# Key, value and fold products of a decoder kernel as row tiles, with their places and the value bias moved

## The chip, the cores and the metric

One Trainium2 chip. The program runs on all 8 NeuronCores, each with two of the 16 batches and without any exchange between them. The metric is the device time of the slowest core in microseconds. The engines are PE (TensorE), DVE (VectorE), ACT (ScalarE), POOL (GpSimd) and SP (SyncE, here only for DMA).

## The reference

Four blocks work one after another on x (16, 56, 128), each added to it. The context ctx_512 is (16, 1500, 64).

```python
x = x + L0_xattn(layernorm(x), ctx_512, ...)   # masked self attention, then cross attention, 16 heads of 32
x = x + L0_ffn(layernorm(x), ...)              # 8 experts, two best weighted
x = x + L1_xattn(layernorm(x), ctx_512, ...)   # cross attention, 16 heads of 8, keys and values from ctx_512
x = x + L1_ffn(layernorm(x), ...)              # 8 experts, the best one
```

The key and value products of the second cross attention, which the change touches, are

```python
kh = (k @ Wk + bk)   # k = v = ctx_512: (16, 1500, 64) @ (64, 128)
vh = (v @ Wv + bv)
scores = einsum('bhqd,bhkd->bhqk', qh, kh) * scale; out = einsum('bhqk,bhkd->bhqd', softmax(scores), vh)
```

In the first one the query and key weights are multiplied ("folded") into one matrix per head, `wq[h] @ wk[h].T`, over the 32 channels of a head, so that the raw normalised context serves as keys and as values.

## The kernel before

Everything is float32, or its replicated form fp32r where exact sums of a high and a low part are used. PE's order is written out by hand in `@block.tensor`, and so are those of ACT, DVE and POOL; engines meet at semaphores. PSUM has 8 banks, and each producer is given banks by hand.

**Phases.** Self attention with its projections, a feed-forward part (`ff1`), the first cross attention (`xa0`, layer `xl0`, a `FoldedLayer`), its feed-forward part (`ff2`), the first mixture (`moe0`), the second cross attention (`xa1`, layer `xl1`), the second mixture (`moe1`). Between them stand layer norms: DVE takes statistics and writes XA, POOL gives the reciprocal deviation (L185), PE transposes XA (L191), ACT copies it to xnT (L198, L200).

**A cross attention** has 4 units of 8 heads, each with 3 steps of 4 tiles of 125 keys. Per tile PE computes scores (L1015 and L1016 in the first, L1208 in the second), a maxima product over 500 keys for the next unit (L674), and per step the values (L1022, L1222). DVE reduces the maxima (L815), ACT takes the exponential (L782). The first unit's maxima come ahead of the steps: four groups of three products (L655) and four DVE reductions (L805), then a transpose (L688).

**Background jobs.** `Background` has 18 jobs in the order `kkkkyyykkyyyvvvvvv`. `bg.pe(pe, n)`, `bg.act(act, n)` and `bg.dve(dve, n)` issue the next n of them on an engine. A k job computes 500 keys of one batch for the second cross attention (L516, copied by ACT at L537). A v job computes 500 values, four products into one bank (L520, copied at L541). A y job transposes 500 normalised context rows for the first one: eight products of 64 columns, two side by side (L527), copied by ACT to YH (L543, the high part); DVE writes the low part to YLM (L552). ctxT holds both batches' context channels, 64 partitions each, and the weights `wk1[u]`, `wv1[u]` have zeros in the other batch's 64 rows. `pe_bank_free` makes PE wait until the last job on a bank has been read.

**The fold** (`pe_fold`, L906) is four products of 128 rows and 512 columns. Its right side WKM holds each head's weights in its own 32 rows and zeros in the others. ACT copies each result (`act_fold`, L921). The value bias (`pe_aside`, L914, `act_value_bias`, L925) is four products of 64 rows with one column.

**Fillers.** `K.keep_clock(bank, n)` (L117) issues n products of 128 x 128 whose result nobody reads.

In a trace every f32 product stands as two PE instructions, so `x16` at L527 is one y job and `x10` at L117 is five fillers.

Of the kernel before, what the change touches and what calls it, by code (L numbers as in the profile page):

```python
# [9 lines left out]
F32 = mybir.dt.float32  # L10
# [15 lines left out]
TT = 125  # L26
# [221 lines left out]
class Hidden:  # L248


    BANKS = (4, 2)

# [205 lines left out]
class Background:  # L458
# [8 lines left out]
    BANKS = {"k": (1, 6, 0, 1, 0, 1), "y": (1, 0, 4, 2, 2, 2), "v": (3, 5, 3, 7, 7, 7)}  # L467
# [38 lines left out]

    def pe(self, pe, n):
        nc, ps = self.K.nc, self.K.ps
        for k, kind, i in self.take("pe", n):
            bank = self.bank(k)  # L510
            self.pe_bank_free(pe, k)
            if kind == "k":
                if i == 0:
                    pe.wait_ge(*self.ctxT_loaded)
                u, at = i // NKC, KC * (i % NKC)
                last = nc.tensor.matmul(ps[:, bank, 0:KC], self.wk1[u], self.ctxT[:, at:at + KC], start=True, stop=True)  # L516
            elif kind == "v":
                u, at = i // NKC, KC * (i % NKC)
                for j in range(4):
                    last = nc.tensor.matmul(ps[0:TT, bank, CH * j:CH * j + CH],  # L520
                                            self.ctxT[:, at + TT * j:at + TT * j + TT], self.wv1[u],
                                            start=True, stop=True, skip_group_check=True)
            else:
                pe.wait_ge(self.y_scaled[i // NKC], 1 if i // NKC else i + 1)
                for j in range(4):
                    for r in (slice(0, 64), slice(64, 128)):
                        last = nc.tensor.matmul(ps[r, bank, TT * j:TT * j + TT], self.K.ytw[:, 4 * i + j, :],  # L527
                                                self.K.ident[0:TT, 0:TT], start=True, stop=True, skip_group_check=True)
            last.then_inc(self.mm_done, 1)

    def act(self, act, n):
        nc, ps, K = self.K.nc, self.K.ps, self.K
        for k, kind, i in self.take("act", n):
            bank = self.bank(k)
            act.wait_ge(self.mm_done, k + 1)
            if kind == "k":
                ins = nc.scalar.activation(K.KL[:, KC * i:KC * i + KC].bitcast(F32), ps[:, bank, 0:KC], ACT.Identity, bias=self.bk)  # L537
            elif kind == "v":
                act.wait_ge(*self.v1_free)
                n = 512 // PAIR_W  # L540
# [74 lines left out]
class CrossAttention:  # L615
# [154 lines left out]
    def act(self, act):  # L770
        nc, K = self.K.nc, self.K
        for st in range(STEPS):
            w, k = divmod(st, UNIT_STEPS)
            for i in range(STEP_T):
# [11 lines left out]
                if st == 0 and i == 0:  # L786
                    self.layer.act_value_bias(act)
# [56 lines left out]
    def dve(self, dve, o):  # L844
        for st in range(STEPS):
# [4 lines left out]
            for i in range(STEP_T):  # L850
# [10 lines left out]
                for _ in range(self.jobs_at.count((st, i, 0)) + self.jobs_at.count((st, i, 1))):  # L861
                    self.bg.dve(dve, 1)
# [4 lines left out]
class FoldedLayer:  # L867
# [14 lines left out]
    Q_BANKS, VB_BANK, O_BANKS, M_BANKS = (6, 7), 5, (0, 1), (5, 3, 2, 5)  # L882

    def __init__(self, K, WQT, WKM, w_loaded, xT, x_ready, wv, wv_last, wv_loaded, lny_g, lny_g_last, lny_b, oT, m_done, filled,
# [7 lines left out]
        self.m_done, self.m_copied = m_done, s("fold_m_copied")  # L892
# [7 lines left out]
    def pe_fold(self, pe, chunks):  # L900
        nc, ps = self.K.nc, self.K.ps
        pe.wait_ge(*self.w_loaded)
        for c in chunks:
            if c == 3:
                pe.wait_ge(self.m_copied, 1)
# [12 lines left out]
    def act_fold(self, act, chunks):  # L918
        for c in chunks:
            act.wait_ge(self.m_done, c + 1)  # L920
            self.K.nc.scalar.copy(self.K.M[c], self.K.ps[:, self.M_BANKS[c], :]).then_inc(self.m_copied, 1)  # L921
# [18 lines left out]
    def values_ready(self, w):  # L940
        return [(self.ones_ready, self.unit(w)[0] + 1)]
# [145 lines left out]
class StackedLayer:  # L1087
# [83 lines left out]
    def dve_early(self, dve, o):  # L1171
        pass

    def act_value_bias(self, act):
        pass
# [221 lines left out]
def build(nc, d, out, K):  # L1397
# [70 lines left out]
    vec_ready, m_done = s("vec_ready"), s("fold_m_done")  # L1468
    fold_read = (m_done, 4)
# [20 lines left out]
    n_y, n_keys, n_first = bg.ORDER.rindex("y") + 1, bg.ORDER.rindex("k") + 1, bg.after("y", NKC)  # L1490
    xl0 = FoldedLayer(K, chunks(fold[:, 0:512]), fold[:, 512:].rearrange("p (c n) -> p c n", c=4), (fold_loaded, 16),
                      xnT[:, :], ln_x2.outs_done[0], A2[0], wv_last, (a2_loaded, 32), col("a2_lny_g"), col("a2_lny_g_last"), col("a2_lny_b"),
                      oT[:, :, :], m_done, [(ylm_filled, 1), (qm_cleared, 1)], (bg.high_done, n_y), (bg.low_done, bg.lows[n_y]),
                      [(bg.mm_done, bg.after("y", NKC)), (bg.mm_done, bg.after("y", 2 * NKC))])
    xa0 = CrossAttention(K, "xa0", 32 ** -0.5, xl0, bg, ((0, 2, 0), (1, 1, 0), (1, 1, 1)))
# [22 lines left out]
    with nc.Block() as block:  # L1518
# [90 lines left out]
        def _(pe):  # L1609
# [8 lines left out]
            bg.pe(pe, 3)  # L1618
            K.keep_clock(7, 4)
# [4 lines left out]
            xl0.pe_fold(pe, range(2))  # L1624
            ln3a.pe(pe)
            bg.pe(pe, 1)
# [4 lines left out]
            xl0.pe_fold(pe, range(2, 3))  # L1631
            bg.pe(pe, NKC)
            ln_x2.pe(pe)
            xl0.pe_fold(pe, range(3, 4))
# [8 lines left out]
            pe.wait_ge(xl0.ql_done, 2 * NB)  # L1643
            xa0.pe_first_max(pe, 2)
            xl0.pe_queries(pe, 2)
            xl0.pe_queries(pe, 3)
# [5 lines left out]
            xl0.pe_aside(pe)  # L1652
# [5 lines left out]
            pe.wait_ge(xl0.vb_copied, 1)  # L1658
            xa0_out.pe(pe)
            K.keep_clock(2, 2)  # L1660
            bg.pe(pe, 1)
            K.keep_clock(2, 5)
# [4 lines left out]
            K.keep_clock(6, 4)  # L1667
            ff2_out.pe(pe)
            bg.pe(pe, 2)
            ln_m0.pe(pe)  # L1670

            pe.wait_ge(bg.high_done, n_y + 3)
# [3 lines left out]
            K.keep_clock(1, 5)  # L1676
            ln_x3.pe(pe)
            K.keep_clock(1, 3)
            xl1.pe_queries(pe)
            K.keep_clock(1, 10)  # L1680

            xa1.pe_first_max(pe, 0)
            xa1.pe_first_max(pe, 1)
            bg.pe(pe, 1)
# [4 lines left out]
            bg.pe(pe, 1)  # L1689
# [4 lines left out]
            bg.pe(pe, 1)  # L1694
            K.keep_clock(xl1.Q_BANK, 4)
            xa1.pe_max_rows(pe, 0)

            pe.wait_ge(bg.high_done, len(bg.jobs))
# [9 lines left out]
        def _(act):  # L1708
# [10 lines left out]
            bg.act(act, 3)  # L1719
# [8 lines left out]
            bg.act(act, 1)  # L1728
            load_table(ACT.Exp)
            xl0.act_fold(act, range(2, 3))  # L1730
# [3 lines left out]
            xl0.act_fold(act, range(3, 4))  # L1734
            xl0.act_queries(act, 0)
            xl0.act_queries(act, 1)
            xl0.act_queries(act, 2)
            xl0.act_queries(act, 3)
            bg.act(act, 2)
            xa0.act_max_rows(act, 0)  # L1740
            xa0.act(act)
            load_table(ACT.Gelu)
            bg.act(act, 1)
# [5 lines left out]
            load_table(ACT.Exp)  # L1749
            ln_x3.act(act)  # L1750
            xl1.act_queries(act)
            bg.act(act, 3)
# [160 lines left out]
```

## Time and profile before

| | |
|---|---|
| median of 3 runs | 206.88 us (206.64 to 207.74) |
| the profiled execution | 207.28 us |
| its span, slowest core | 205.5 us |
| spans of the 8 cores | 203.7 to 205.5 us |
| PE, DVE, ACT, POOL busy | 195.6, 112.0, 115.2, 54.5 us |
| mean granted TensorE clock of each core | 1.000 |

The span runs from the first to the last instruction of a core; the execution's time has 1.78 us around it. Times in rows are from the span's start. In the chain of waits each piece is the work that the end of the kernel depended on at that time; a piece called "issue" is a wait of PE that shows no engine's work as its cause.

### The profile page before, as it was taken

The numbers are of one execution on the slowest core, as the hardware profiler recorded it, in microseconds if no ns is written. First come the engines' busy times: TensorE is split into PE (matmuls) and PEld (weight loads), VectorE is DVE, ScalarE is ACT, GpSimd is POOL, SyncE is SP. The second block draws the span as 40 slices with busy tenths as digits, with TensorE's granted clock in tenths as the row PEclk, the third lists the DMA queues.
The fourth block names the chain that finished last, engine by engine and source line by source line (L and its number), as shares of the span: only waits on it lengthen the run. The fifth ranks groups of instructions, "written<-read, shape, count | busy, mean of one in ns | idle before, by whom it ended". The sixth has DMA issues, their size and how long they took to land.

```text
span 205.5 us, 4408 instructions; the slowest of 8 cores (203.7 to 205.5 us)
## 1 busy us (share of the span) xinstructions
PE 195.6 (95%) x1769; PEld 152.4 (74%) x1769; DVE 112.0 (54%) x246; ACT 115.2 (56%) x282; POOL 54.5 (27%) x58
## 2 busy tenths in 40 slices
PE   8989899799899999999999999999999998999995
PEld 8966657567565665645499899899777786779994
DVE  5267778897674766601042372349798984023421
ACT  2238697256685476565334466532678768852662
POOL 5605646520099991000010300133000000103000
DMA  5999960000000799969930000099400000000000
GB/s 133 260 240 272 309 203 3 2 0 3 0 0 5 150 187 220 210 134 341 357 122 0 5 0 0 27 341 268 186 3 3 0 3 2 3 3 0 0 3 11
DMA packets 3603, 20.60 MB, mean 100 GB/s; under 512 B 545, under 2 KB 1045, under 8 KB 2431
## 3 DMA queue, kind: packets, MB, share of 16 engines
q1 hardware_dynamic: 3583, 20.32, 35.9%
q8 instruction: 14, 0.23, 0.5%
q14 instruction: 6, 0.05, 0.1%
HBM read 15.65 MB, written 0.06 MB: 76 GB/s over the span
## 4 chain that ended last, share of the span: by engine, by line
PE 75%; DMA 7%; DVE 7%; ACT 4%; SPq 2%; issue 2%; POOL 1%
PE ps L1022 10%; PE ps L117 8%; DMA arena<-in_ctx 7%; PE ps L674 7%; PE ps L1308 7%; PE ps L1299 7%; PE ps L1015 6%; PE ps L1016 5%; PE ps L1222 5%; PE ps L1208 4%; PE ps L520 3%; DVE xa_MP L815 2%; PE ps L241 2%; PE ps L655 2%; PE ps L527 2%
## 5 line engine op out<-in xcount | busy, mean ns | idle before, releaser
L782 ACT ACTIVATE arena<-ps 125x448 f32<-125x448 f32 x96 | 47.9, 544 | 21.2 <-PE ps L1016 13.1
L815 DVE TENSOR_REDUCE xa_MP<-ps 112x1 f32<-112x500 f32 x72 | 44.8, 674 | 13.7 <-PE ps L674 13.2
L117 PE MATMUL ps<-minus_half 128*128 128x128 f32 x204 | 29.8, 297 | 1.1 <-POOL euler L1564 0.9
L117 PEld LDWEIGHTS ps<-minus_half 128*128 128x128 f32 x204 | 27.6, 210 | 3.4 <-issue 2.0
L1335 ACT ACTIVATE arena<-ps,consts 128x112 f32<-128x112 f32 x64 | 17.2, 359 | 12.1 <-PE ps L1308 12.1
L185 POOL TENSOR_TENSOR ln_rstd<-ln_var,minus_half 112x1 f32<-112x1 f32 x9 | 5.1, 568 | 62.2 <-DVE ln_var L169 62.2
L1022 PE MATMUL ps<-arena,ytw 125*64 125x448 f32 x96 | 20.6, 551 | 0.0
L1208 PE MATMUL ps<-Q,KS 128*125 128x224 f32 x96 | 18.3, 285 | 1.2 <-ACT Q L767 0.8
L1208 PEld LDWEIGHTS ps<-Q,KS 128*125 128x125 f32 x96 | 15.6, 186 | 5.2 <-issue 1.8
L1015 PE MATMUL ps<-Q,YH 128*125 128x448 f32 x48 | 18.8, 392 | 0.0
L1016 PE MATMUL ps<-QM,YLM 128*125 128x448 f32 x48 | 17.5, 365 | 0.0
L1308 PE MATMUL ps<-xnT,W 128*128 128x112 f32 x128 | 16.8, 277 | 0.0
L1299 PE MATMUL ps<-W,arena 128*112 128x128 f32 x128 | 16.3, 273 | 0.0
L1308 PEld LDWEIGHTS ps<-xnT,W 128*128 128x128 f32 x128 | 15.4, 192 | 0.3
L1299 PEld LDWEIGHTS ps<-W,arena 128*112 128x112 f32 x128 | 14.8, 177 | 0.0
L674 PE MATMUL ps<-KS,Q 128*112 128x500 f32 x36 | 14.3, 407 | 0.0
L1015 PEld LDWEIGHTS ps<-Q,YH 128*125 128x125 f32 x48 | 8.9, 185 | 7.1 <-issue 5.3
L674 PE MATMUL ps<-YH,Q 128*112 128x500 f32 x36 | 14.0, 399 | 0.0
L805 DVE TENSOR_REDUCE xa_MX<-ps 112x1 f32<-112x1500 f32 x8 | 13.3, 1710 | 1.2 <-PE ps L655 1.2
L1388 DVE SCALAR_TENSOR_TENSOR X<-ps,gate,X 112x128 f32<-112x128 f32 x16 | 5.6, 351 | 14.6 <-PE ps L1299 14.3
L1222 PE MATMUL ps<-arena,V 125*32 125x112 f32 x384 | 11.9, 262 | 0.3 <-ACT arena L782 0.3
L1022 PEld LDWEIGHTS ps<-arena,ytw 125*64 125x64 f32 x96 | 5.8, 136 | 8.1 <-issue 4.9
(175 smaller groups left out, 293.5 us busy)
## 6 DMA issues: line engine op xcount, KB each, us to landing
W<-in_w SPq DMA_DIRECT2D x4, 2048.0 KB
KS<-W SPq DMA_DIRECT2D x12, 375.0 KB, 6.9
V<-in_fold SPq DMA_DIRECT2D x1, 1280.0 KB, 17.3
arena<-in_a SPq DMA_DIRECT2D x2, 512.0 KB, 12.4
arena<-in_a SPq DMA_DIRECT2D x1, 1024.0 KB, 6.8
arena<-in_a SPq DMA_DIRECT2D x3, 256.0 KB, 7.5
arena<-in_ctxT SPq DMA_DIRECT2D x1, 750.0 KB, 12.1
arena<-in_ctx SPq DMA_DIRECT2D x1, 672.0 KB
```

The source lines that it names most:

```text
L117: self.nc.tensor.matmul(self.ps[:, bank, 0:128], some, some, start=True, stop=True, skip_group_check=True)
L674: nc.tensor.matmul(K.ps[0:BR, self.MAX_BANKS[n % len(self.MAX_BANKS)], 0:KC], rows, keys, start=True, stop=True).then_inc(self.mx_mm, 1)
L782: nc.scalar.activation(K.PT[:, st % 2, i, :], K.ps[0:TT, self.SCORE_BANKS[n % len(self.SCORE_BANKS)], 0:UC], ACT.Exp, scale=self.scale).th ...
L815: nc.vector.tensor_reduce(K.xa_MP[0:BR, i:i + 1], K.ps[0:BR, self.MAX_BANKS[n % len(self.MAX_BANKS)], 0:KC], axis=AX.X, op=ALU.max).then_i ...
L1015: nc.tensor.matmul(out, K.YH[:, keys], K.Q[:, cols], start=True, stop=False)
L1016: return nc.tensor.matmul(out, K.YLM[:, keys], K.QM[:, cols], start=False, stop=True)
L1022: last = nc.tensor.matmul(bank[64 * j:64 * j + 64, 0:UC], self.K.ytw[:, NTT * u + t + j, :], pt[:, j, :], start=t == 0, stop=t == NTT - 2, ...
L1208: last = nc.tensor.matmul(out[:, self.GC * g:self.GC * g + self.GC], K.KS[:, 2 * G + g, KEYS * u + TT * t:KEYS * u + TT * t + TT], K.Q[:, ...
L1222: last = nc.tensor.matmul(bank[32 * q:32 * q + 32, 0:cols], self.K.v1[:, VW * (n + q):VW * (n + q) + 32], pt[:, j, cols * q:cols * q + col ...
L1299: last = nc.tensor.matmul(ps[0:T, bank, 0:CH], K.hT[:, e % 2, f, :], self.W2[:, e, f, :], start=f == 0, stop=f == NF - 1)
L1308: last = nc.tensor.matmul(ps[:, self.H_BANKS[e % 2], T * f:T * f + T], self.W1[:, e, 128 * f:128 * f + 128], self.xT, start=True, stop=Tru ...
L1335: nc.scalar.activation(K.hT[:, e % 2, f, :], ps[:, self.H_BANKS[e % 2], T * f:T * f + T], ACT.Gelu, bias=self.b1[:, NF * e + f:NF * e + f ...
```

## The change

**Products.** Key and value jobs are issued as pairs, one job for each batch: the two products use partitions 0 to 63 and 64 to 127 of the weights and of ctxT and write to two banks. Jobs 2i and 2i + 1 are now batches 0 and 1 of the same 500 keys (`part`), and ACT's targets follow. The fold is sixteen products of 32 rows and 128 columns, four row groups in turn into banks 0 to 3; all four copies wait for the last of them and read a quarter of each of four banks.

```diff
+    def pe_pair(self, pe, k, kind, i):
...
+        if kind == "k":
...
+            for u in range(NB):
+                nc.tensor.matmul(ps[:, self.bank(k + u), 0:KC], self.wk1[u][half[u], :], self.ctxT[half[u], at:at + KC],
+                                 start=True, stop=True).then_inc(self.mm_done, 1)
+            return
+        for j in range(4):
+            for u in range(NB):
+                last = nc.tensor.matmul(ps[0:TT, self.bank(k + u), CH * j:CH * j + CH],
+                                        self.ctxT[half[u], at + TT * j:at + TT * j + TT], self.wv1[u][half[u], :],
+                                        start=True, stop=True, skip_group_check=True)
...
-            nc.tensor.matmul(ps[:, self.M_BANKS[c], :], self.WQT[:, c, :], self.WKM[:, c, :], start=True, stop=True
-                             ).then_inc(self.m_done, 1)
...
+            for j in range(4):
+                r = slice(32 * j, 32 * j + 32)
+                last = nc.tensor.matmul(ps[:, self.M_BANK + j, 128 * c:128 * c + 128], self.WQT[r, c, :],
+                                        self.WKM[r, c, 128 * j:128 * j + 128], start=True, stop=True, skip_group_check=True)
+        last.then_inc(self.m_done, 1)
```

**Banks.** Background jobs, the hidden layer (4, 2 to 4, 5), the value bias (5 to 7) and the fold have other banks, with the waits that follow from them. The first unit's values in bank 5 wait for the low part of the y job that used it.

```diff
-    BANKS = {"k": (1, 6, 0, 1, 0, 1), "y": (1, 0, 4, 2, 2, 2), "v": (3, 5, 3, 7, 7, 7)}
+    BANKS = {"k": (1, 6, 0, 4, 0, 1), "y": (4, 5, 0, 5, 2, 2), "v": (3, 6, 3, 6, 0, 1)}
...
-    xa0 = CrossAttention(K, "xa0", 32 ** -0.5, xl0, bg, ((0, 2, 0), (1, 1, 0), (1, 1, 1)))
+    xl0.value_bank_free = (bg.low_done, NKC + 1)
+    xa0 = CrossAttention(K, "xa0", 32 ** -0.5, xl0, bg, ((0, 0, 2), (0, 2, 0), (1, 1, 0)))
```

The last two lines set the y jobs within the steps: (0, 2, 0) is step 0, tile 2, on all engines; (0, 0, 2) is a job of DVE alone.

**Places.** The fourth key job moves ahead of the self attention's values. The fold is done at once, behind the self attention's output. PE, ahead of the first cross attention, from the first attention's second projection (L241) on; L527 is a y job, L953 the queries; before:

```order
L241 MATMUL ps<-arena,oT 112x128 x4
L906 MATMUL ps<-V 128x512
L527 MATMUL ps<-consts,ytw 64x125 x24
L191 MATMUL ps<-consts,XA 128x112
L906 MATMUL ps<-V 128x512
L953 MATMUL ps<-xnT,W 128x112 x8
```

and after, where L550 is the y job and L981 the queries:

```order
L241 MATMUL ps<-arena,oT 112x128 x4
L117 MATMUL ps<-minus_half 128x128 x2
L550 MATMUL ps<-consts,ytw 64x125 x8
L117 MATMUL ps<-minus_half 128x128 x2
L550 MATMUL ps<-consts,ytw 64x125 x8
L117 MATMUL ps<-minus_half 128x128 x2
L550 MATMUL ps<-consts,ytw 64x125 x8
L191 MATMUL ps<-consts,XA 128x112
L117 MATMUL ps<-minus_half 128x128 x2
L981 MATMUL ps<-xnT,W 128x112 x8
```

The three y jobs stand apart between fillers, and the two fold products are gone from between them and around the transpose.

The value bias products stand ahead of the third group of first maxima, and a y job has their old place behind the transpose of the maxima. On PE, step 0's end and step 1's start in the first cross attention (L1022 and L1050 are the values), before:

```order
L674 MATMUL ps<-YH,Q 112x500
L527 MATMUL ps<-consts,ytw 64x125 x8
L1022 MATMUL ps<-arena,ytw 64x448 x4
L527 MATMUL ps<-consts,ytw 64x125 x8
L1015 MATMUL ps<-Q,YH 125x448
```

and after:

```order
L700 MATMUL ps<-YH,Q 112x500
L550 MATMUL ps<-consts,ytw 64x125 x8
L1050 MATMUL ps<-arena,ytw 64x448 x4
L1043 MATMUL ps<-Q,YH 125x448
L1044 MATMUL ps<-QM,YLM 125x448
```

The y job behind the values is gone; in step 0 one y job stands at the place of the one before.

The value jobs stand as pairs behind the first attention's output (pair, then seven fillers, in place of two fillers, a job and five fillers), behind the second projection (pair and six fillers in place of two jobs), and behind the bias product of the second attention, ahead of five fillers and the layer norm's transpose (L1117 and L1145 are the bias product). None is left among the second attention's first maxima. PE there, from L655's first six products to the transpose of the maxima (L688), before:

```order
L655 MATMUL ps<-KS,Q 112x500 x6
L520 MATMUL ps<-arena 125x128 x4
L117 MATMUL ps<-minus_half 128x128 x4
L655 MATMUL ps<-KS,Q 112x500 x3
L520 MATMUL ps<-arena 125x128 x4
L655 MATMUL ps<-KS,Q 112x500 x3
L117 MATMUL ps<-minus_half 128x128 x5
L520 MATMUL ps<-arena 125x128 x4
L117 MATMUL ps<-minus_half 128x128 x4
L688 MATMUL ps<-consts,xa_MX 4x112
```

and after (L681 and L714 are the same two lines):

```order
L681 MATMUL ps<-KS,Q 112x500 x6
L117 MATMUL ps<-minus_half 128x128 x10
L681 MATMUL ps<-KS,Q 112x500 x3
L117 MATMUL ps<-minus_half 128x128 x6
L681 MATMUL ps<-KS,Q 112x500 x3
L117 MATMUL ps<-minus_half 128x128 x15
L714 MATMUL ps<-consts,xa_MX 4x112
```

Three value jobs are gone, and 13 fillers between and behind the maxima products have become 31.

ACT: the fourth key copy stands ahead of the self attention's copies and the third and fourth fold copies behind the hidden layer's activations; the value bias copy is between the second and third query copies, and V is copied two jobs at a time, the last two ahead of the layer norm's copy behind the first mixture. DVE: one y half stands behind the fourth maximum of step 0, the next behind the sixth.

## Rows read from the trace of the kernel before

**Rows 1.** The page, part 1: busy time, share of the span, instructions.

```profile
PE 195.6 (95%) x1769; PEld 152.4 (74%) x1769; DVE 112.0 (54%) x246; ACT 115.2 (56%) x282; POOL 54.5 (27%) x58
```

**Rows 2.** Windows: busy us (instructions) by engine, granted clock, DMA share, GB/s.

```profile
134.00:138.00 4.00, 4.00 (x34) 3.80 (x34) 1.45 (x5) 1.45 (x4) 0.84 (x2) 1.00 1.00 340
```

**Rows 3.** The chain of waits, 29 to 37 us: start, us, what.

```profile
29.23 0.89 PE ps L241 x8
...
32.98 1.07 PE ps L527 x16
...
34.30 0.87 PE ps L906 x2
...
35.17 1.79 PE ps L953 x16
```

**Rows 4.** The same chain, first steps of the first cross attention.

```profile
45.49 0.98 PE ps L914 x8
...
50.48 0.40 PE ps L1015
...
53.57 1.50 PE ps L1022 x8
...
55.07 0.52 issue
...
55.59 1.07 PE ps L527 x16
...
60.61 1.65 PE ps L1022 x8
```

**Rows 5.** The same chain, from the first attention's end to the mixture.

```profile
102.54 1.31 PE ps L117 x10
...
106.98 0.87 PE ps L520 x8
...
107.85 1.12 PE ps L117 x10
...
112.80 1.76 PE ps L520 x16
```

**Rows 6.** The same chain, from the first mixture to the second attention.

```profile
131.85 1.31 PE ps L117 x10
...
138.56 0.87 PE ps L520 x8
...
144.54 0.89 PE ps L117 x8
```

**Rows 7.** Timeline: start, us, engine, line, operation, [idle before <- releaser]; what PE waits for.

```profile
108.01 0.41 DVE L179 TENSOR_SCALAR XA<-ps,ln_mv,ln_rstd 112x128 f32<-112x128 f32 x1 [0.54 <-POOL ln_rstd L185]
...
114.75 0.31 PE L191 MATMUL ps<-consts,XA 112*128 112x112 f32 x1 [0.21 <-DVE XA L179]
...
132.69 0.35 DVE L179 TENSOR_SCALAR XA<-X,ln_mv,ln_rstd 112x128 f32<-112x128 f32 x1 [0.66 <-POOL ln_rstd L185]
...
137.93 6.60 DVE L805 TENSOR_REDUCE xa_MX<-ps 112x1 f32<-112x1500 f32 x4 [0.88 <-PE ps L655]
```

**Rows 8.** The chain once more, 46 to 70 us, a product behind a full one.

```profile
51.31 0.20 PE ps L1015
```

**Rows 9.** Timeline of ACT and PE, 19 to 31 us.

```profile
19.76 1.02 ACT L393 COPY arena<-ps 128x480 f32<-128x480 f32 x2 [0.58 <-PE ps L348]
...
24.13 1.98 PE L906 MATMUL ps<-V 128*128 128x512 f32 x4 [0.48 <-DMA V<-in_fold]
...
26.86 0.45 ACT L200 ACTIVATE xnT<-ps,consts 128x112 f32<-128x112 f32 x1
...
30.90 1.93 PE L527 MATMUL ps<-consts,ytw 125*64 125x125 f32 x32
```

**Rows 10.** Timeline of DVE in the first steps.

```profile
47.00 3.61 DVE L815 TENSOR_REDUCE xa_MP<-ps 112x1 f32<-112x500 f32 x6 [0.44 <-PE ps L674]
...
51.24 0.74 DVE L552 SCALAR_TENSOR_TENSOR YLM<-ps,consts,YH 64x500 fp32r<-64x500 f32 x1 [0.64 <-ACT YH L543]
```

More of the change, by code:

```diff
@@ L248 @@
 class Hidden:
-    BANKS = (4, 2)
+    BANKS = (4, 5)
     def __init__(self, K, xT, x_ready, W, w_loaded, bias, hT):
@@ L505, in pe_bank_free, with part @@
                 pe.wait_ge(self.low_done, self.lows[before[-1] + 1])
+    def part(self, i):
+        return i % NB, i // NB
+    def pe_pair(self, pe, k, kind, i):
+        nc, ps = self.K.nc, self.K.ps
+        at = KC * (i // NB)
+        half = [slice(CTX_C * u, CTX_C * u + CTX_C) for u in range(NB)]
+        for u in range(NB):
+            self.pe_bank_free(pe, k + u)
+        if kind == "k":
+            if i == 0:
+                pe.wait_ge(*self.ctxT_loaded)
+            for u in range(NB):
[3 more added lines that the diff above has]
+        for j in range(4):
+            for u in range(NB):
+                last = nc.tensor.matmul(ps[0:TT, self.bank(k + u), CH * j:CH * j + CH],
+                                        self.ctxT[half[u], at + TT * j:at + TT * j + TT], self.wv1[u][half[u], :],
+                                        start=True, stop=True, skip_group_check=True)
+                if j == 3:
+                    last.then_inc(self.mm_done, 1)
     def pe(self, pe, n):
@@ L510, in pe @@
             bank = self.bank(k)
+            if kind != "y":
+                if i % NB == 0:
+                    self.pe_pair(pe, k, kind, i)
+                continue
             self.pe_bank_free(pe, k)
[L512 to L528, printed above, removed]
+            if i == 2:
+                pe.wait_ge(*self.folded)
+            pe.wait_ge(self.y_scaled[i // NKC], 1 if i // NKC else i + 1)
+            for j in range(4):
+                for r in (slice(0, 64), slice(64, 128)):
+                    last = nc.tensor.matmul(ps[r, bank, TT * j:TT * j + TT], self.K.ytw[:, 4 * i + j, :],
+                                            self.K.ident[0:TT, 0:TT], start=True, stop=True, skip_group_check=True)
             last.then_inc(self.mm_done, 1)
@@ L536, in act @@
             if kind == "k":
-                ins = nc.scalar.activation(K.KL[:, KC * i:KC * i + KC].bitcast(F32), ps[:, bank, 0:KC], ACT.Identity, bias=self.bk)
+                u, at = self.part(i)
+                at = KEYS * u + KC * at
+                ins = nc.scalar.activation(K.KL[:, at:at + KC].bitcast(F32), ps[:, bank, 0:KC], ACT.Identity, bias=self.bk)
             elif kind == "v":
                 act.wait_ge(*self.v1_free)
-                n = 512 // PAIR_W
+                n, (u, at) = 512 // PAIR_W, self.part(i)
+                i = NKC * u + at
                 ins = nc.scalar.copy(K.V1[:, n * i:n * i + n, 0:PAIR_W], ps[0:TT, bank, :].rearrange("p (n c) -> p n c", n=n))
@@ L860, in dve @@
                     self.layer.dve_aside(dve)
-                for _ in range(self.jobs_at.count((st, i, 0)) + self.jobs_at.count((st, i, 1))):
+                for _ in range(sum(self.jobs_at.count((st, i, j)) for j in range(3))):
                     self.bg.dve(dve, 1)
@@ L940, in values_ready @@
     def values_ready(self, w):
-        return [(self.ones_ready, self.unit(w)[0] + 1)]
+        return [(self.ones_ready, self.unit(w)[0] + 1)] + ([self.value_bank_free] if w == 0 else [])
     def pe_queries(self, pe, c):
@@ L1623, in _ @@
             sa_out.pe(pe)
-            xl0.pe_fold(pe, range(2))
+            pe.wait_ge(bg.high_done, 4)
+            xl0.pe_fold(pe)
+            K.keep_clock(6, 5)
             ln3a.pe(pe)
-            bg.pe(pe, 1)
+            K.keep_clock(6, 3)
             ff1.pe(pe)
@@ L1630, in _ @@
             ff1_out.pe(pe)
-            xl0.pe_fold(pe, range(2, 3))
-            bg.pe(pe, NKC)
+            K.keep_clock(6, 2)
+            bg.pe(pe, 1)
+            K.keep_clock(6, 2)
+            bg.pe(pe, 1)
+            K.keep_clock(6, 2)
+            bg.pe(pe, 1)
             ln_x2.pe(pe)
-            xl0.pe_fold(pe, range(3, 4))
+            K.keep_clock(6, 2)
             xl0.pe_queries(pe, 0)
@@ L1675, in _ @@
             xl1.pe_bias(pe)
-            K.keep_clock(1, 5)
+            bg.pe(pe, 2)
+            pe.wait_ge(moe0.acc_done, 5)
+            K.keep_clock(2, 5)
             ln_x3.pe(pe)
-            K.keep_clock(1, 3)
+            K.keep_clock(2, 3)
             xl1.pe_queries(pe)
-            K.keep_clock(1, 10)
+            K.keep_clock(2, 10)
+            pe.wait_ge(bg.high_done, len(bg.jobs))
             xa1.pe_first_max(pe, 0)
             xa1.pe_first_max(pe, 1)
-            bg.pe(pe, 1)
+            K.keep_clock(7, 6)
             pe.wait_ge(xl1.qs_done, NB)
@@ L1693, in _ @@
             pe.wait_ge(xa1.first_max, 3)
-            bg.pe(pe, 1)
-            K.keep_clock(xl1.Q_BANK, 4)
+            K.keep_clock(xl1.Q_BANK, 10)
             xa1.pe_max_rows(pe, 0)
-            pe.wait_ge(bg.high_done, len(bg.jobs))
             xa1.pe(pe)
@@ L1727, in _ @@
             ff1.act(act)
-            bg.act(act, 1)
+            xl0.act_fold(act, range(2, 4))
             load_table(ACT.Exp)
-            xl0.act_fold(act, range(2, 3))
             bg.act(act, NKC - 1)
@@ L1733, in _ @@
             bg.act(act, 1)
-            xl0.act_fold(act, range(3, 4))
             xl0.act_queries(act, 0)
             xl0.act_queries(act, 1)
+            xl0.act_value_bias(act)
             xl0.act_queries(act, 2)
```

60 lines of the change are left out of this document (31 added, 29 removed).

## The prediction

> **What bounds the kernel now.** I read the page first. PE is busy 95% of the span [rows 1], and the granted clock is at its upper level, 2.4 GHz, in the late stretches too, 1.00 [rows 2]. The 95% says little, since many of PE's products are fillers at L117 that compute nothing. So I went through the chain of waits in order of time, and at each place that the diff touches asked which engine gets there last. The chain runs on PE through most of the kernel: through the y jobs (L527) and the fold product ahead of the first cross attention [rows 3], through its first steps [rows 4], and through fillers and value jobs (L520) in the later places [rows 5, 6]. The timeline then tells how much later than its data PE is there [rows 7]. The profiled execution took 207.28 us with a span of 205.5 us; the median of the runs shown is 206.88 us. I sum changes against the profiled one and put them on both.
>
> **What a product costs.** Every f32 product stands as two instructions. Four value products take 0.87 us [rows 5], so 0.218 each. One fold product takes 0.87 [rows 3]. Ten filler instructions, five fillers, take 1.12 [rows 5], so 0.223 each. A change of tile shape shows too: five fillers behind column-tiled products take 1.31 [rows 5], 0.19 more; a scores product behind a y job takes 0.40 [rows 4] and behind a full one 0.20 [rows 8]; values take 1.65 behind full products and 1.50 behind a y job of their own shape [rows 4]. So I count 0.15 into a tiled shape and 0.19 out of it.
>
> No row of before has two row groups under the same columns. A pair of value jobs is eight products of 64 rows: side by side it takes 0.87, in turn 1.74. I take 0.87 + 0.15 in + 0.19 out = 1.21, since column-tiled products do reach their full overlap: eight instructions of 448 columns in 1.50 us are 0.187 each, half of 448 x 2 passes at 2.4 GHz (0.373) [rows 4]. The fold's sixteen quarters are 0.87 side by side and 4 x 0.87 = 3.48 in turn; I take 0.87 + 0.15 + 0.19 = 1.21 there too.
>
> **1. Ahead of the first cross attention.** The key pairs end before the transposes need PE, and the fourth key copy now on ACT, some 0.6 us, goes into the 0.58 that ACT had idle ahead of its next copy [rows 9]; both 0. The fold starts where its DMA lets it, at 24.13 [rows 9], and is over at 24.13 + 1.21 = 25.34; five fillers bring PE to 26.46, the transpose to 26.70, and ACT, in order, comes to xnT only behind a fold copy, at 26.86 [rows 9]: 0, if the products lie side by side. Then the y jobs. Before, PE finishes L241 at 29.23 + 0.89 = 30.12 [rows 3], then does a fold product and the first two y jobs, these in a row in 1.93 [rows 9], and ends the third at 32.98 + 1.07 = 34.05 [rows 3]. Now each y job stands alone between two fillers (0.45), so each pays the shape twice: 30.57 start, 31.57 end; plus 0.45 and 0.19, 32.21; 33.21; 33.85; 34.85. That is 0.80 later. What was in front of the queries, the last fold product of 0.87, is gone, so that now xnT is last: transpose to 35.09 (0.24), ACT's copy of 0.45 [rows 9] to 35.56. The queries start at 35.60 and not 35.17 [rows 3]: **+0.43**. From there DVE's queries and maxima carry the shift on. The value bias products moved to 39.3, where PE waits for the first of four reductions, 1.65 us each on DVE by their like, 6.60 / 4 [rows 7]; they take 0.98 [rows 4] and fit: 0. The key pair ends before the fourth reduction; without that cover it would cost 1.0.
>
> **2. The first steps of the first cross attention.** One y job (1.00) moves to the place that the bias products (0.98) left [rows 4]: +0.02, which I drop. In the steps two y jobs remain of three. Before, PE ran y, values, waited 0.52 for a bank, and ran the third y, 1.07 [rows 4]. Now the wait has no cause: the two y jobs that share bank 2 stand three tiles apart. Gone are 1.07 + 0.52 = **-1.59**. Is DVE next in line? From 47.00 its maxima take 3.61 / 6 = 0.60 each, a y half 0.74 [rows 10]. Four maxima, the added half and two more end at 51.35; the next half starts there and not at 51.24, since DVE was idle 0.64 before it [rows 10]. So DVE is 0.1 late and no more. The steps behind are paced by PE, so the gain stays. Queued behind the wait on the value bank are PE's values only, and the y half on DVE ends some 3 us earlier.
>
> **3. Behind the first attention's output.** Before: 0.45 of fillers, 0.87 of values, 1.12 of fillers, PE done at 108.97 [rows 5], its data there at 108.42 [rows 7]. Now pair and seven fillers: 0.15 + 0.87 + 0.19 + 1.57 = 2.78 against 2.44: **+0.34**.
>
> **4. Behind the second projection.** Before: 1.76 of values from 112.80 [rows 5], then PE waits for XA until 114.75 [rows 7], and the fillers wait for a copy of V. Now 0.15 + 0.87 + 0.19 + 1.34 = 2.55, so 115.35; the copies of V are done by then. The transposed xnT is 0.5 later, but the wait on V ahead of the mixture is gone: **+0.10**.
>
> **5. Behind the first mixture.** Before: bias product, five fillers, transpose at 131.85 + 1.31 = 133.16 [rows 6]; XA is ready at 133.04 [rows 7]. Now a pair stands between, which adds 0.87 and a shape change of 0.15: PE reaches the transpose 1.02 later, and nothing else can be last: **+1.02**.
>
> **6. The first maxima of the second cross attention.** The three value jobs (3 x 0.87) go, and 18 fillers come (18 x 0.223 = 4.01), among and behind the four groups of maxima products: +1.40. Does PE set the end here? Its chain is unbroken from 138.56 to 144.54 + 0.89 = 145.43 [rows 6], and DVE's four reductions end at 137.93 + 6.60 = 144.53 [rows 7]: PE is 0.9 us late already, so each added filler is paid: **+1.40**. The last filler group, 0.89 long before, grows to 2.24 behind the same data.
>
> **Sum.** 0.43 - 1.59 + 0.34 + 0.10 + 1.02 + 1.40 = +1.70. Profiled 207.28 + 1.70 = 208.98; on the median 208.6 us.
>
> **Rivals.**
>
> *A. Loads in turn.* Loads may share one path whatever their rows. A full value product has two loads in 0.218 us, 0.109 each; sixteen loads in turn make a pair 1.74. Then 3 x 0.87 comes on top, and the fold's 3.48 bring the transpose to 29.3, which puts xnT 2.4 us back: 208.6 + 2.6 + 2.4 = 213.6. It decides as soon as a pair takes over 1.5. For it: no row shows row groups overlapping. Against: the full overlap of column tiles. Chance 0.08.
>
> The Trainium skill, page "TensorE: Matmul & The Clock Gate", Part 2, says that a weight load's time follows its columns and that its rows don't matter. By that rule the halved rows save nothing in loading, which speaks for A. No run here shows it for two row groups; Part 3 of the page says that a load overlaps matmuls in flight only where the row group differs, and gives four row tiles of 512 columns a speed-up of 3.07. An estimate by that figure for the fold would be 3.48 / 3.07 = 1.13, with which xnT stays where it is and the forecast too.
>
> *B. The fillers are cover.* In places 3, 5 and 6 the data, not PE, might be last, the modelled ends of PE being too late. Then only 0.43 - 1.59 + 0.10 = -1.06 remain: 205.8, faster. It decides where added PE time stays under DVE's slack; in place 6 PE is already 0.9 late and in place 5 0.12 [rows 6, 7], so I give it only 0.15.
>
> *C. Shape changes are free* between row tiles, fillers and lone y jobs, the 0.15 and 0.19 being drains of other products. Place 1 then gives 0, place 3 0, place 4 0, place 5 +0.87 less the 0.19 that five fillers there cost before, 0.68; sum -1.59 + 0.68 + 1.40 = +0.49: 207.4, within half a per cent. For it: the transpose at 34.05 follows a y job at once. Chance 0.22.
>
> *D. DVE takes the gain of place 2.* Two y halves instead of one stand among its first maxima, and the maxima's three banks come free as DVE reads them. If DVE has no room for the added half, its 0.74 comes back: 209.3. Against it is the 0.64 that DVE was idle there [rows 10]. Chance 0.10.
>
> **How the numbers follow.** The forecast has 0.45. Half a per cent (1.03 us) is about what a measurement of this kernel can tell from no change. Faster by more, under 205.85: B, 0.15. Within: C and 0.02 of the forecast's lower edge, 0.24. Slower: 0.43 of the forecast with D and A, 0.61. The range goes from 205.8, the middle of B, to 210.6, past D and a pair that overlaps only by half; outside lie half of B and all of A, 0.16.
>
> **What would show it.** Right: the pairs' rows take 0.9 to 1.1 us; the third of three y jobs ends near 34.85; no wait before the last y job in the steps and scores that start about 1.2 us earlier than 56.66; the transpose behind the mixture 1.0 us later behind it; DVE's four reductions done 1.5 to 2.5 us before PE transposes their maxima. Wrong: a pair at 1.7 (A), PE waiting for XA behind the mixture (B), lone y jobs without 0.19 behind them (C), PE waiting for maxima to be read in the first steps (D), or a granted clock under 1.00 anywhere behind 5 us, as PE has more idle time than before at 44.5.

## The result and the profile after

| | us |
|---|---|
| before, median | 206.76 (206.59 to 207.74) |
| after, median | 208.97 (208.92 to 210.21) |
| ratio after to before | 1.0117, 95% interval 1.0093 to 1.0141 |
| forecast | 208.6, range 205.8 to 210.6 |
| profiled execution after, its slowest span | 209.0, 207.1 |

The kernel became slower by 2.2 us. By the page's part 1, PE is busy for 198.2 us in 1873 instructions, against 195.6 us in 1769 before [rows 1].

**What a product costs now.** The chain of waits of after, on its slowest core (core 7). L525 is a key pair, L530 a value pair, L550 a y job, L981 the queries, L1050 values, L1043 scores:

```profile
16.24 1.04 PE ps L525 x4
...
30.27 1.00 PE ps L550 x16
31.27 0.64 PE ps L117 x4
...
35.35 2.05 PE ps L981 x16
...
54.02 1.50 PE ps L1050 x8
55.52 0.40 PE ps L1043
...
105.32 1.07 PE ps L530 x16
106.39 1.76 PE ps L117 x14
```

A value pair takes 1.07, where a count of 0.87 + 0.15 stood, and the seven fillers behind it 1.76, of which 0.19 is the change of shape. Lone y jobs take 1.00 and their fillers 0.64 instead of 0.45. The first sixteen query instructions take 2.05 instead of 1.79 [rows 3]; they now come behind a wait for xnT and not behind a running product (the other sixteen, at 41.41 behind running products, take 1.77). Scores behind the first step's values start at 55.52 with no wait ahead of them; before they started 1.14 later, at 55.59 + 1.07 = 56.66 [rows 4].

**The sum by place.** Before's slowest core (core 6) stands against after's slowest (core 7), and beside them core 0 of each, which is like most of the others. The next two fences are the chain of waits of core 0, before and then after, at the same eight points: first scores' group, scores behind the first step's values, the projection (L241) behind the first cross attention, xnT (L200), the first mixture, queries of the second attention, Q behind its first maxima, and DVE's last X.

```profile
45.49 0.91 PE ps L674 x3
...
55.65 0.39 PE ps L1015
...
103.77 1.75 PE ps L241 x16
...
108.10 0.45 ACT xnT L200
...
115.03 1.87 PE ps L1308 x16
...
133.08 0.88 PE ps L1125 x8
...
144.58 1.06 ACT Q L767 x4
...
202.11 0.35 DVE X L1388
```

```profile
46.30 0.91 PE ps L700 x3
...
54.88 0.40 PE ps L1043
...
102.93 1.75 PE ps L241 x16
...
107.64 0.45 ACT xnT L200
...
114.74 1.87 PE ps L1333 x16
...
133.71 0.88 PE ps L1153 x8
...
146.59 1.06 ACT Q L794 x4
...
204.10 0.35 DVE X L1413
```

The differences of these rows are +0.81, -0.77, -0.84, -0.46, -0.29, +0.63, +2.01 and +1.99; each place's own part is the step from one to the next. The column of the slowest cores is taken in the same way from their own chains.

| place | forecast | slowest cores | core 0 |
|---|---|---|---|
| 1, ahead of the first cross attention | +0.43 | +0.44 | **+0.81** |
| 2, its first steps | -1.59 | -1.58 | -1.58 |
| its other steps | 0 | -0.07 | -0.07 |
| 3, behind the first attention's output | +0.34 | +0.38 | +0.38 |
| 4, behind the second projection | +0.10 | +0.17 | +0.17 |
| 5, behind the first mixture | +1.02 | +0.93 | +0.92 |
| 6, first maxima of the second | +1.40 | +1.42 | +1.38 |
| sum to the last row | +1.70 | +1.67 | +1.99 |

**Where place 1 got its other 0.4.** PE on core 0, the timeline of before, then of after (start, us, engine, line, operation, [idle <- releaser]); L906 and L933 are the fold:

```profile
23.26 1.88 PE L906 MATMUL ps<-V 128*128 128x512 f32 x4
25.37 0.32 PE L191 MATMUL ps<-consts,XA 112*128 112x112 f32 x1 [0.23 <-DVE XA L179]
...
27.93 1.04 PE L241 MATMUL ps<-arena,oT 128*112 128x128 f32 x8
...
33.98 1.26 PE L953 MATMUL ps<-xnT,W 128*128 128x112 f32 x10
```

```profile
23.31 1.17 PE L933 MATMUL ps<-V 32*128 32x128 f32 x32
24.41 1.38 PE L117 MATMUL ps<-minus_half 128*128 128x128 f32 x10
25.64 0.26 PE L191 MATMUL ps<-consts,XA 112*128 112x112 f32 x1
...
28.14 1.03 PE L241 MATMUL ps<-arena,oT 128*112 128x128 f32 x8
...
34.70 2.04 PE L981 MATMUL ps<-xnT,W 128*128 128x112 f32 x16
```

On core 0 the fold starts right behind the projection, at 23.26, and the transpose waits for XA, which DVE gives at 25.31 (at 25.28 in after). With five fillers behind the new fold PE reaches the transpose at 25.64. The second projection is then 0.21 late, 0.05 of it already at the fold, and the first steps 0.81. The 0.60 between the two are the lone y jobs and the query products' 2.05.

On the core that the page of before shows (core 6), data from outside hid the fillers. Its fold waited for a DMA until 24.13 [rows 9], but the chain of waits runs over another one, the context's; ACT has the work on the context (L586) in its queue ahead of the fold copy:

```profile
5.62 15.00 DMA arena<-in_ctx
...
25.75 0.73 ACT ytw L586
```

No other core of before was held by it. Core 6 was the slowest because of this, and so the one that I read. That place 1 comes out at +0.44 on the slowest cores, beside a forecast of +0.43, is luck. After's slowest core was late for another reason, its first projection, which waited for its input; core 6 of before, then core 7 of after:

```profile
8.74 1.12 PE L318 MATMUL ps<-xnT,arena 128*128 128x112 f32 x8 [0.17 <-ACT xnT L200]
```

```profile
9.05 1.15 PE L318 MATMUL ps<-xnT,arena 128*128 128x112 f32 x8 [0.92 <-DMA arena<-in_a]
```

From the first projection to the first steps it is 37.8 to 37.9 on all eight cores of after. In before it is 37.0 on six of them, 37.4 on core 4 and 37.8 on core 6. So place 1 costs 0.9 on most cores, and 0.1 against the one core that was read.

### The profile page after: what moved, and what is told of

Read it like the earlier page. It is cut to its first block, busy times and chain, and to the rows that moved or that the text cites. A ratio compares the mean times of both kernels' runs of the same rounds, so it can differ in the third digit from the quotient of the medians.

```text
span 207.1 us, 4617 instructions; the slowest of 8 cores (206.5 to 207.1 us)
## 1 busy us (share of the span) xinstructions
PE 198.2 (96%) x1873; PEld 157.1 (76%) x1873; DVE 112.2 (54%) x246; ACT 114.9 (55%) x282; POOL 54.5 (26%) x58
## 4 chain that ended last, share of the span: by engine, by line
PE 84%; DVE 5%; DMA 4%; ACT 4%; issue 2%; SPq 0%; DVEq 0%
PE ps L117 13%; PE ps L1050 10%; PE ps L700 7%; PE ps L1333 7%; PE ps L1324 7%; PE ps L1043 6%; PE ps L1044 5%; PE ps L1247 5%; PE ps L1233 4%; DMA arena<-in_a 4%; PE ps L550 3%; PE ps L241 3%; DVE xa_MP L840 2%; PE ps L681 2%; PE ps L981 2%
## 5 line engine op out<-in xcount | busy, mean ns | idle before, releaser
L117 PE MATMUL ps<-minus_half 128*128 128x128 f32 x284 | 39.5, 288 | 0.9 <-POOL euler L1591 0.9
L117 PEld LDWEIGHTS ps<-minus_half 128*128 128x128 f32 x284 | 36.3, 200 | 4.4 <-issue 2.7
L1050 PE MATMUL ps<-arena,ytw 125*64 125x448 f32 x96 | 20.6, 551 | 0.0
L1043 PE MATMUL ps<-Q,YH 128*125 128x448 f32 x48 | 18.8, 391 | 0.0
L1043 PEld LDWEIGHTS ps<-Q,YH 128*125 128x125 f32 x48 | 8.9, 185 | 7.7 <-issue 5.8
L700 PE MATMUL ps<-KS,Q 128*112 128x500 f32 x36 | 14.3, 406 | 0.0
L700 PE MATMUL ps<-YH,Q 128*112 128x500 f32 x36 | 14.0, 398 | 0.0
L1050 PEld LDWEIGHTS ps<-arena,ytw 125*64 125x64 f32 x96 | 5.8, 136 | 8.3 <-issue 4.9
```

What stands on the lines that cost most here:

```text
L117: self.nc.tensor.matmul(self.ps[:, bank, 0:128], some, some, start=True, stop=True, skip_group_check=True)
L700: nc.tensor.matmul(K.ps[0:BR, self.MAX_BANKS[n % len(self.MAX_BANKS)], 0:KC], rows, keys, start=True, stop=True).then_inc(self.mx_mm, 1)
L1043: nc.tensor.matmul(out, K.YH[:, keys], K.Q[:, cols], start=True, stop=False)
L1050: last = nc.tensor.matmul(bank[64 * j:64 * j + 64, 0:UC], self.K.ytw[:, NTT * u + t + j, :], pt[:, j, :], start=t == 0, stop=t == NTT - 2, ...
```

## The experiments

The table has each kernel against before's runs on the same chip. "To the steps" is the start of core 0's first steps (45.49 before, 46.30 after), "from the steps" the time from there to DVE's last X (156.62 before, 157.80 after).

| kernel | median us | ratio to before (95%) | to the steps | from the steps |
|---|---|---|---|---|
| after, again | 208.69 | 1.0099 (1.0073 to 1.0125) | 46.42 | 157.86 |
| full_rows | 211.06 | 1.0188 (1.0164 to 1.0213) | 47.34 | 159.46 |
| outer (one time) | 210.68 | | 46.57 | 159.43 |
| y_row | 209.25 | 1.0095 (1.0069 to 1.0121) | 45.38 | 157.83 |
| f_less | 207.51 | 1.0008 (0.9981 to 1.0034) | 46.62 | 155.72 |
| e_less | 209.00 | 1.0111 (1.0083 to 1.0139) | 46.12 | 157.34 |
| steps_undone | 211.85 | 1.0248 (1.0222 to 1.0274) | 46.53 | 159.50 |
| lean | 204.16 | **0.9873** (0.9847 to 0.9899) | 45.33 | 154.20 |
| lean, again | 204.48 | 0.9890 (0.9853 to 0.9927) | 45.43 | 154.17 |
| lean_full_rows | 206.42 | 0.9991 (0.9978 to 1.0004) | 46.58 | 155.49 |
| before_trimmed | 206.94 | 0.9994 (0.9965 to 1.0023) | 45.21 | 155.78 |

My theory was the prediction's: the row groups do lie side by side, and the places of the jobs and added fillers cost more than they save. The rivals: loads in turn (A), fillers as cover (B), free shape changes (C), DVE takes the gain (D).

### Do row groups overlap, and when?

`full_rows` gives the pairs their zero rows back:

```diff
-        half = [slice(CTX_C * u, CTX_C * u + CTX_C) for u in range(NB)]
+        half = [slice(0, 128) for u in range(NB)]
```

> The changed kernel with the key and value pairs multiplied over all 128 rows again, zeros included; places, banks, fillers and the fold stay. It shows what the row halves bring by themselves, and so what the places cost. My theory: the halves lie side by side, so a value pair goes from 1.07 us and a shape change of 0.19 behind it to 1.74 in a row, which is paid in full in each of the three places (3 x 0.48), and the two early key pairs push the self attention's transposes past ACT's copies by 0.5 to 1 us. In all 1.9 to 2.5 us over the changed kernel's 208.97: 210.9 to 211.5. Rival (the halves bring nothing because PE is not last in these places): within 0.5 of 209.0.

Its chain of waits (slowest core), a key pair and a value pair:

```profile
15.91 1.68 PE ps L525 x4
...
105.82 1.75 PE ps L530 x16
```

So 64 rows side by side save 0.68 of a value pair and 0.64 of a key pair. The time is in the expected span. Key pairs weren't free of the path either: on core 0 the steps start 1.0 later, 0.3 of it because the first projection starts at 8.69 and not at 8.41.

The key pairs also tell that it is the products and not only their loads that run at the same time. Over 128 rows an instruction of 500 columns takes 1.68 / 4 = 0.42. By the prediction's count of columns (an estimate: 2 x 500 at 2.4 GHz are 0.417) that is the columns' own time, with none left for a load to give back, and still the pair of 64 rows takes 1.04.

`outer` keeps 64 rows but issues one batch's four products and then the other's:

```diff
-        for j in range(4):
-            for u in range(NB):
+        for u in range(NB):
+            for j in range(4):
```

> The changed kernel with the eight products of a value pair in another order: four of the lower rows, then four of the upper rows, not in turn. If products lie side by side only when neighbours in program order differ in their row group, a pair takes 1.6 to 1.75 us in place of 1.07 and the kernel gets 1.6 to 2.0 us slower. If the two halves run as two independent streams whatever the order, the pair stays at 1.07.

```profile
104.93 1.61 PE ps L530 x16
```

The same products, in another order, take 1.61 (core 0) instead of 1.07: they overlap where the program's neighbours differ in row group, and in this order only one border does. Rival A, by which all loads run in turn, is out, and with it the rule of the Trainium skill (page "TensorE: Matmul & The Clock Gate", Part 2) read as if rows never mattered to a stream; that page's Part 3, by which a load overlaps matmuls in flight only where the row group differs, agrees with 1.07 against 1.61. The fold's quarters were not run in another form; 1.10 for all sixteen, where in turn they would take 3.48, says the same of four row groups.

### The y jobs between fillers

`y_row` puts the three y jobs in a row again, without the three groups of two fillers ahead of them:

```diff
-            K.keep_clock(6, 2)
-            bg.pe(pe, 1)
-            K.keep_clock(6, 2)
-            bg.pe(pe, 1)
-            K.keep_clock(6, 2)
-            bg.pe(pe, 1)
+            bg.pe(pe, NKC)
             ln_x2.pe(pe)
             K.keep_clock(6, 2)
```

> The changed kernel without the three groups of two fillers ahead of and between the y jobs; the three y jobs stand in a row, as before the change. My theory of place 1: the lone y jobs cost two shape changes and 0.45 of fillers each. Without them the third y job waits for DVE's scaling (near 32.4 on a core whose context arrives early) and ends 0.8 to 1.1 us earlier, and the queries start as much earlier: 207.9 to 208.2. Rival (shape changes and fillers lie beside DVE's layer norm there): at most 0.2 gained, 208.8 to 209.0.

Its timeline of PE, core 0:

```profile
31.93 1.07 PE L550 MATMUL ps<-consts,ytw 125*64 125x125 f32 x16 [0.38 <-DVE ytw L632]
...
33.78 2.04 PE L981 MATMUL ps<-xnT,W 128*128 128x112 f32 x16
```

From L241, here at 27.92, to the queries it is 5.86 instead of 6.56: 0.70 back, then DVE's scaling of the y rows is last. The time as a whole did not follow: it fell little or not at all, and I missed it by over 1 us. From the steps to the end core 0 takes 157.83, as in after, so nothing behind the steps took the gain. Two things stood against it. On cores 3, 4 and 7 the fold waited for its DMA, to 24.01 on core 4, and the steps began up to 0.9 later than on core 0, so the slowest span fell only from 207.1 to 206.5. And 2.8 us lay outside the slowest span, where after has 1.9; it was 2.7 to 2.8 in three executions of y_row. Why is open.

### The fillers of places 5 and 6

`f_less` takes 18 of the 31 fillers around the second attention's first maxima away (two groups of six gone, the last cut from ten to four):

```diff
-            K.keep_clock(7, 6)
...
-            K.keep_clock(xl1.Q_BANK, 6)
             xa1.pe_first_max(pe, 3)
...
-            K.keep_clock(xl1.Q_BANK, 10)
+            K.keep_clock(xl1.Q_BANK, 4)
```

> The changed kernel with 13 fillers, the number of before, and not 31 among and behind the first maxima of the second cross attention. My theory of place 6: PE sets the end, with 31 fillers it is 2.4 us behind DVE's fourth reduction, so that taking 18 out (4.0 us) makes DVE's four reductions the bound and gains 2.2 to 2.5 us: 206.5 to 206.8. Rival (the fillers hold the clock up): the granted clock falls to its lower level in the second cross attention or just before, and the kernel is no faster than 209 or slower.

The chain, core 0, and windows of the same stretch (us, busy by engine, granted clock, DMA share, GB/s):

```profile
137.87 6.61 DVE xa_MX L830 x4
```

```profile
138.00:142.00 4.00, 2.94 (x17) 2.13 (x16) 4.00 (x3) 0.00 (x0) 2.42 (x3) 1.00 1.01 283
```

The part behind the steps' start is 2.08 shorter, now DVE's reductions are last, and the transpose (L714) follows them at 144.53. The granted clock stays at 1.00, its 2.4 GHz level, though PE is busy 2.94 of 4 us. The gain passes 1.40 since the value jobs are gone too and PE was 0.9 late already in before [rows 6, 7]. The time was 0.7 above what I expected; in the profile the fold waited for its DMA until 24.5 on the slowest cores (1 and 2), and the steps began 0.85 later there than on core 0, which took back part of the gain.

`e_less` leaves out only the five fillers between the pair and the transpose behind the mixture:

```diff
             pe.wait_ge(moe0.acc_done, 5)
-            K.keep_clock(2, 5)
             ln_x3.pe(pe)
```

> The changed kernel without the five fillers (1.31 us with their shape change) between the value pair behind the first mixture and the layer norm's transpose. My theory of place 5: PE came about 1.0 us later than XA there, because the pair stands on top of fillers that just filled the wait. Without them the transpose waits for XA again and starts 0.9 to 1.1 us earlier: 0.9 to 1.1 us under the changed kernel. Rival (ACT's two copies of V ahead of its xnT copy are what is late): PE transposes earlier, but xnT is written no more than 0.3 us earlier, and at most 0.3 us is gained.

The chain, core 0, and then ACT's timeline:

```profile
132.57 0.16 ACT xnT L198
```

```profile
131.48 1.08 ACT L567 COPY V<-ps 125x512 f32<-125x512 f32 x2 [1.15 <-PE ps L530]
```

Here 0.52 came back and not 1.1: XA is ready at 131.57, but ACT has the pair's two copies of V in its queue ahead of xnT, and they can start only when the pair is complete. That is the cause that the expectation's rival named; the size lies between the rival's 0.3 and my 0.9. In the changed kernel itself ACT was not last: it stood idle 0.34 ahead of xnT. The measured time did not fall by it. In the profile seven cores have shorter spans (205.5 to 206.3, against 206.3 to 206.8 in after, again), but on core 5 the last transfer ended 1 us later than on the others, so its span was 207.1.

### The steps

`steps_undone` moves the y jobs back to the places that before gave them within the steps, and leaves nothing behind the maxima's transpose:

```diff
-    xa0 = CrossAttention(K, "xa0", 32 ** -0.5, xl0, bg, ((0, 0, 2), (0, 2, 0), (1, 1, 0)))
+    xa0 = CrossAttention(K, "xa0", 32 ** -0.5, xl0, bg, ((0, 2, 0), (1, 1, 0), (1, 1, 1)))
...
             xa0.pe_max_rows(pe, 0)
-            bg.pe(pe, 1)
```

> The changed kernel with the y jobs where they stood before, one in step 0 and two around the values of step 1, and none behind the maxima's transpose. My theory of place 2: the steps start 1.0 us earlier, but y, values, wait for the bank and y take 1.07 + 0.52 more, so that scores behind them come 0.5 to 0.6 us later than in the changed kernel, and so does the end: +0.5 to +0.6. Rival (DVE paces the first steps, so that where the jobs stand makes no difference but for their sum): within 0.15 of the changed kernel.

The chain, core 0:

```profile
45.20 1.19 DVE Q L1004 x4
...
55.11 0.52 issue
...
56.70 0.40 PE ps L1043
```

I had counted the emptied slot as 1.0 saved. It saves nothing: the maxima start at 46.53, in after, again at 46.42, since they wait for four pieces of Q from DVE. The y job there is free, and place 2 is worth its whole 1.59 (from the steps on 159.50 against 157.86, 1.64). The median rose by more, 3.2 us: on three of the eight cores more was lost. Windows of one of them, core 5, and then of the same core in after:

```profile
44.00:48.00 4.00, 2.21 (x9) 1.24 (x8) 3.57 (x8) 2.28 (x7) 0.00 (x0) 0.94 0.00 0
48.00:52.00 4.00, 4.00 (x24) 2.88 (x24) 2.72 (x5) 1.64 (x4) 0.00 (x0) 0.64 0.00 0
```

```profile
44.00:48.00 4.00, 3.21 (x26) 1.78 (x24) 3.56 (x8) 2.73 (x7) 0.40 (x2) 1.00 0.00 0
```

The granted clock falls to the 1.2 GHz level for most of 48 to 52, after a stretch in which PE was busy 2.21 of 4 us; a maxima product (L700) takes 0.41 there instead of 0.23, and the scores behind the first step's values start 1.3 later than on core 0. Core 0 had the same 2.21 and kept 1.00. It was not one odd execution: in each of the six executions of this kernel three to six cores, not always the same, have a mean clock of 0.992 over the whole span, and no core has under 0.999 in those of after, again. In after PE is 3.21 busy in the same window and the clock stays at 1.00 on all eight cores. So the job in the gap also holds the clock, on the cores where it would fall. The Trainium skill (page "TensorE: Matmul & The Clock Gate", Part 1) describes such a fall behind idle time.

### The lean kernel, and what it lives on

`lean` keeps the change and takes out the fillers that the traces showed on the path: y_row's three groups, f_less's 18, the five of place 5, seven to two in place 3, six to two in place 4, five to one behind the fold.

> The changed kernel with fillers taken out in all six places where PE was last: one in place of five behind the fold, none between the y jobs, two in place of seven and two in place of six behind the first two value pairs, none in place of five behind the third, 13 in place of 31 at the second attention's first maxima. By my sum -0.7 (y jobs), -0.2 (fold), -0.8 (first pair, down to where XA is last), -0.2 (second), -1.0 (third), -2.1 (maxima): 4 to 5 us under the changed kernel, 204 to 205, some 2 us faster than the kernel before. Rival (the fillers hold the clock): stretches with a granted clock of 1.2 GHz show up behind one of these places, and the gain is under 3 us or turns into a loss.

Its chain, core 0:

```profile
31.39 0.34 DVE ytw L632
...
105.19 0.42 DVE XA L179
...
130.15 0.59 ACT V L567
...
135.06 6.61 DVE xa_MX L830 x4
```

It is 1.3% faster than before and beats both kernels. Data, not fillers, are last now at the places where they were taken out: XA, DVE's y rows, ACT's V, DVE's maxima. Repeated beside the next two on another chip:

> The same kernel as the run called lean, again and beside the next two on one chip. Its verdict there was 0.9873; I expect 0.985 to 0.990 once more, about 2.4 us under before.

It gave 0.9890. `lean_full_rows` is lean with the one-line edit of full_rows:

> The lean kernel with key and value pairs over all 128 rows again, as in before, everything else as in the lean one; the result is the same. If lying side by side is needed for the gain, each value pair costs 1.74 instead of 1.07 us (the rows of the earlier full-row run). Of three value pairs the first and the third have PE close to last in the lean kernel (its transposes follow at once), the second has some slack, and the key pairs reach the fold: 3 x 0.67 less what waits anyway, so +1.3 to +2.3 against the lean kernel, or ratio 0.993 to 0.999 to before. The rival: with few fillers behind the pairs PE has time to spare at each place, and the full rows cost under 0.5; then the row groups were not what the lean kernel lives on.

The whole gain is gone, 1.9 us. Core 0 shows 1.15 ahead of the steps, 0.3 of it a later first projection and the rest the key pairs, and 1.3 behind them. Behind the first attention's output, core 0:

```profile
104.93 1.54 PE ps L530 x14
...
106.98 0.59 ACT V L567
107.58 0.35 ACT xnT L200
```

The longer pair holds ACT's copies of V, and these hold xnT, so PE's spare time does not help. `before_trimmed` takes fillers out of before: four in place 3, two in place 5, nine in place 6.

> The kernel before with fillers taken out where its chain of waits ran over them with the data already there: four behind the first attention's output (0.55 to be had, 108.97 against 108.42), two behind the first mixture (0.12), nine among and behind the second attention's first maxima (2.0 of PE time, of which DVE's reductions allow 0.9). Expected -1.57 in all, ratio 0.992 to 0.993. If that is so, part of what the lean kernel gains is to be had without the change, and the change's own part is the rest, about 1.0. The rival: the clock falls where PE now waits, and the time stays or rises; then windows show a granted clock under 1.00 behind 105 us.

From the steps' start core 0 gains 0.84, not 1.57, and the time nothing that can be told. On core 1 the context's transfer ended at 20.98, and as on core 6 of before the chain runs from there over ACT: all behind it was 1.7 later than on core 0, which is in that run's slowest span. So trimming alone doesn't reach lean (0.9890 against 0.9994 on the same chip). From the steps on lean is 1.6 ahead of before_trimmed, 154.17 against 155.78, as much as place 2 gave. That gain comes from moving a y job, not from the row groups. The row groups keep the pairs short enough for it to show: with full rows lean_full_rows is as slow as before.

## Why the prediction held, point by point

- **What a product costs: right within 0.08.** Pairs take 1.07 with the entry (1.02 forecast) and 0.19 behind it, the fold 1.10 (1.02 with its entry). A is out (outer, full_rows), C too: y jobs between fillers cost the 0.19 each, and taking the fillers out gave 0.70.
- **Place 1: the mis-sized term.** The step that failed is "0, if the products lie side by side" for the fold and its five fillers, and with it "The queries start at 35.60 and not 35.17: +0.43". On the cores that no transfer holds up the fillers bind, 0.16 on core 0, and place 1 costs 0.81 there. A second term was left out: "the queries start at 35.60" counts their start, but behind a wait the products themselves take 2.05 and not 1.79, 0.26 more. The 0.38 more of core 0 is about the miss of the median, 208.97 against 208.6. The profiled execution took 209.0, and 208.98 was forecast; that this agrees better is luck, since its place 1 compares a core held by one transfer with a core held by another. The third y job's 0.80 was right (0.79 on the slowest cores, from L241 on).
- **Place 2: right**, -1.58, with the wait gone and DVE not in the way, so D is out; steps_undone returned all of it. "One y job moves to the place that the bias products left: +0.02" was right in size; that the slot costs nothing at all, and that work in it holds the clock, I did not see.
- **Places 3, 4, 6: right** within 0.07. f_less showed 6 directly.
- **Place 5: right**, +0.92 for 1.02. "Nothing else can be last" held with 0.34 us to spare: without the fillers ACT's copies of V are last, so that of the +0.92 only 0.52 can be had back by taking fillers out.
- **B** is out: in places 3, 5 and 6 the added PE time came through as +0.38, +0.92 and +1.38.

Open stay the 2.8 us outside the span of y_row and why a core's last transfer ended late in e_less. The moved banks, the moved value bias and the fold's quarters had no run of their own.

## What to carry to other kernels

Halving a product's rows pays only when neighbours in the program use different row groups, and the gain has to be taken at the path: here, on one chip, the same edit was 1.0% slower or 1.3% faster by its fillers alone. When a step gets shorter, cut the fillers around it to what the next engine's data allow, and look at the windows for the clock; leave work in a gap that PE would otherwise idle through. Sum changes on an ordinary core as well as on the slowest, since one late transfer there can hide what most cores pay, and a match on the slowest core can be luck.

## What the runs showed of the hardware

- Eight float32 products of 64 rows and 128 columns in two alternating row groups take 1.07 us, in two blocks 1.61, over 128 rows 1.75. Two of 64 rows and 500 columns take 1.04 in two row groups and 1.68 over 128 rows.
- With the same PE activity (2.21 of 4 us) the granted clock fell to the 1.2 GHz level on three cores and not on five, and on other cores in the kernel's other executions; in f_less a stretch at 2.94 of 4 us kept 1.00 on core 0.
- Transfers of the same size end at different times on the cores of one execution, and whole spans move with them: in f_less two cores' fold waited until 24.5 and their steps began 0.85 later than core 0's; in before one core's context transfer ended at 20.6 and its steps began 1.0 later than core 0's.
